# Spline corrections of a Perceiver block's last stage: added to DRAM by indirect accumulating DMAs instead of on the chip

## The edit

`place_last`, the spreading and the additions to `xres` are gone. SyncE stores whole tiles of 512 KB as soon as `base(i)` is done. The matmul that picks each token's scale and extremes now picks a fourth column, the number of its tile; VectorE adds the token's position (`64 * token`) and writes an index. At the end GpSimd waits for the four stores, the indices and `u`, and issues four indirect DMAs, one for each token tile, that add 128 pieces of 16 elements (64 bytes) to the output in DRAM. Two `iota` are new at the start of GpSimd's program.

```diff
--- before.py
+++ after.py
@@ -149,6 +149,8 @@
         lsum = sb("lsum", [P, NT])
         linv = sb("linv", [P, NT])
         got = sb("got", [P, NT, 4])
+        pos = sb("pos", [P, NT])
+        index = sb("index", [P, NT], mybir.dt.uint32)
         rec = sb("rec", [P, 2, NT])
         hmax = sb("hmax", [P, 2])
         hbias = sb("hbias", [P, 4])
@@ -193,7 +195,6 @@
 
         vflat = val[:].rearrange("p t e -> p (t e)")
         nval = NT * SLICE
-        wide = [vflat[:, D:2 * D], raw[:, 0, 0:D], raw[:, 0, D:2 * D], raw[:, 1, 0:D]]
         ubuf = vflat[:, 0:3 * nval].rearrange("p (n i j) -> p n i j", n=3, i=NT)
         ohT = slot[0:TILES, 1, 1, HALF:HALF + NT * P].rearrange("p (i t) -> p i t", i=NT)
 
@@ -242,9 +243,9 @@
         xff_ready, gamma_done = sem("xff_ready"), sem("gamma_done")
         xf_ready, sign_ready = sem("xf_ready"), sem("sign_ready")
         mm_ready, mm_full, mm_taken = sem("mm_ready"), sem("mm_full"), sem("mm_taken")
-        delta_ready, wide_ready, wide_last = sem("delta_ready"), sem("wide_ready"), sem("wide_last")
+        delta_ready, index_ready, scattered = sem("delta_ready"), sem("index_ready"), sem("scattered")
         gath_ready, rows_picked, picked = sem("gath_ready"), sem("rows_picked"), sem("picked")
-        tile_done, stored = [sem(f"tile_done{i}") for i in range(NT)], sem("stored")
+        stored = sem("stored")
 
         block = ctx.enter_context(nc.Block())
 
@@ -429,11 +430,11 @@
             sp.dma_start(gam, gamma.partition_broadcast(P)).then_inc(affine_full, 16)
             sp.dma_start(bet, beta.partition_broadcast(P)).then_inc(affine_full, 16)
 
-            for i, hf in ((0, 0), (0, 1), (2, 0), (1, 0), (2, 1), (3, 0), (1, 1), (3, 1)):
-                sp.wait_ge(tile_done[i], hf + 1)
-                cols = slice(hf * HALF, (hf + 1) * HALF)
-                sp.dma_start(out[i * P:(i + 1) * P, cols], xres[:, i, cols]).then_inc(stored, 16)
-            sp.wait_ge(stored, 16 * 2 * NT)
+            for i in range(NT):
+                sp.wait_ge(base_ready, i + 1)
+                sp.dma_start(out[i * P:(i + 1) * P, :], xres[:, i, :]).then_inc(stored, 16)
+            sp.wait_ge(stored, 16 * NT)
+            sp.wait_ge(scattered, 16 * NT)
 
         @block.gpsimd
         def _(pool):
@@ -442,6 +443,9 @@
             chain.link(nc.gpsimd.memset(ident[:], 0.0))
             nc.gpsimd.affine_select(out=ident[:], in_=ident[:], compare_op=ALU.not_equal, fill=1.0, base=0,
                                     pattern=[[-1, P]], channel_multiplier=1).then_inc(consts_ready, 1)
+            nc.gpsimd.iota(pos[:], [[P * TILES, NT]], base=0, channel_multiplier=TILES,
+                           allow_small_or_imprecise_dtypes=True)
+            nc.gpsimd.iota(gath[:, 3:4], [[0, 1]], base=0, channel_multiplier=1, allow_small_or_imprecise_dtypes=True)
             nc.gpsimd.memset(power[:], -0.5).then_inc(consts_ready, 1)
 
             def rsqrt(k, n):
@@ -547,13 +551,13 @@
             rsqrt(4 * NT - 2, 2 * ((NT - 1) % 2))
             base(NT - 1)
             rsqrt(4 * NT - 1, 2 * ((NT - 1) % 2) + 1)
-            for i in range(2):
-                pool.wait_ge(wide_ready, i + 1)
-                for hf in range(2):
-                    r = xres[:, i, hf * HALF:(hf + 1) * HALF]
-                    nc.gpsimd.tensor_tensor(r, r, wide[i][:, hf * HALF:(hf + 1) * HALF],
-                                            ALU.add).then_inc(tile_done[i], 1)
-                    pool.wait_ge(tile_done[i], hf + 1)
+            pool.wait_ge(stored, 16 * NT)
+            pool.wait_ge(index_ready, 1)
+            pool.wait_ge(delta_ready, 1)
+            slices = out.rearrange("n (t j) -> (n t) j", j=SLICE)
+            for i in range(NT):
+                nc.gpsimd.indirect_dma_start(slices, bass.IndirectOffsetOnAxis(index[:, i:i + 1], 0),
+                                             ubuf[:, 0, i, :], None, compute_op=ALU.add).then_inc(scattered, 16)
 
         @block.scalar
         def _(act):
@@ -844,15 +848,6 @@
                 act.wait_ge(xf_ready, i + 1)
                 nc.scalar.activation(signs, xff, ACT.Sign).then_inc(sign_ready, 1)
 
-            def place_last():
-
-                act.wait_ge(delta_ready, 1)
-                w3 = wide[NT - 1].rearrange("p (t j) -> p t j", t=TILES)
-                for j in range(SLICE):
-                    ins = nc.scalar.activation(w3[:, :, j], onehot[:, NT - 1, :].bitcast(F32), ACT.Identity,
-                                               scale=ubuf[:, 0, NT - 1, j:j + 1])
-                ins.then_inc(wide_last, 1)
-
             for u in range(NU + 2):
                 if u >= HEADS and u < NU and u % HEADS == 13:
                     sign(u // HEADS - 1)
@@ -869,7 +864,6 @@
                 cols = slice(hf * HALF, (hf + 1) * HALF)
                 act.wait_ge(xf_ready, NT + hf)
                 nc.scalar.activation(signs[:, cols], xff[:, cols], ACT.Sign).then_inc(sign_ready, 1)
-            place_last()
 
         @block.vector
         def _(dve):
@@ -1554,7 +1548,9 @@
 
 
             dve.wait_ge(picked, NT)
-            chain.link(V.tensor_copy(got[:, :, 0:3], psum[:, 4, 0:4 * NT].rearrange("p (i n) -> p i n", n=4)[:, :, 0:3]))
+            chain.link(V.tensor_copy(got[:], psum[:, 4, 0:4 * NT].rearrange("p (i n) -> p i n", n=4)))
+            dve.wait_ge(consts_ready, 2)
+            V.tensor_tensor(index[:], got[:, :, 3], pos[:], ALU.add).then_inc(index_ready, 1)
             sc, lo, hi = (got[:, :, n] for n in range(3))
             u, n16 = ubuf[:, 0], ubuf[:, 1]
             wide_in = [P, NT, SLICE]
@@ -1585,22 +1581,6 @@
             chain.link(V.tensor_tensor(u, entries[:, 1, :, :, 0], n16, ALU.mult))
             chain.link(V.tensor_tensor(u, entries[:, 0, :, :, 0], u, ALU.add))
             V.tensor_tensor(u, u, sc.unsqueeze(2).to_broadcast(wide_in), ALU.mult).then_inc(delta_ready, 1)
-            dve.wait_ge(delta_ready, 1)
-
-
-            for i in range(NT - 1):
-                t3 = [P, TILES, SLICE]
-                V.tensor_tensor(wide[i].rearrange("p (t j) -> p t j", t=TILES),
-                                onehot[:, i, :].bitcast(F32).unsqueeze(2).to_broadcast(t3),
-                                u[:, i, :].unsqueeze(1).to_broadcast(t3), ALU.mult).then_inc(wide_ready, 1)
-            for i in (NT - 2, NT - 1):
-                if i == NT - 1:
-                    dve.wait_ge(wide_last, 1)
-                else:
-                    dve.wait_ge(wide_ready, NT - 1)
-                for hf in range(2):
-                    r = xres[:, i, hf * HALF:(hf + 1) * HALF]
-                    V.tensor_tensor(r, r, wide[i][:, hf * HALF:(hf + 1) * HALF], ALU.add).then_inc(tile_done[i], 1)
 
         @block.tensor
         def _(pe):
@@ -2039,7 +2019,7 @@
 
             pe.wait_ge(gath_ready, 1)
             for i in range(NT):
-                nc.tensor.matmul(psum[:, 4, 4 * i:4 * i + 3], ohT[:, i, :].bitcast(F32), gath[:, 0:3], start=True,
+                nc.tensor.matmul(psum[:, 4, 4 * i:4 * i + 4], ohT[:, i, :].bitcast(F32), gath[:], start=True,
                                  stop=True).then_inc(picked, 1)
 
             pe.wait_ge(ht_out, NU)
```

## The computation

```python
xn = layernorm(x) * ln_gamma + ln_beta                  # x here: layernorm of the residual
input_sigs = sign(xf)                                   # 512 x 1024
best_cluster = argmax(input_sigs @ cluster_sigs.T)      # 8 clusters
tile_idx = argmax(where(in_cluster, input_sigs @ tile_sigs.T, -inf))   # 64 tiles
tok_dims = DIMS[tile_idx]                               # 16 columns in a row, of 1024
x_slice = take_along_axis(xf, tok_dims)
u = clip((x_slice - mn) / (mx - mn + 1e-8), 0, 1 - 1e-6)   # mn, mx: extremes of the tile's tokens
gi = int(u * 16)
delta = (bases[tile, j, gi] + slopes[tile, j, gi] * (u - gi / 16) * 16) * output_scale[tile]
out = zeros_like(xf).at[rows, tok_dims].set(delta)      # 16 of 1024 columns of each row
return x + out                                          # x here: layernorm of the residual; the sum is added to the residual
```

## The kernel as it stood

| what | value |
|---|---|
| time, median of 3 runs | 1274.2 us (1273.82 to 1275.33) |
| the profiled execution: time | 1274.3 us |
| the profiled execution: span | 1272.5 us |
| PE busy | 1217.4 us (96%) |
| DVE busy | 772.8 us (61%) |
| ACT busy | 493.7 us (39%) |
| POOL busy | 98.0 us (8%) |
| DMA queues | one dynamic hardware queue (q1), 104.48 MB, and two of instructions |
| written to DRAM | 2.10 MB |

### Its profile

How to read it: one execution, slowest core, us unless ns; L and a number is a source line. 1 busy time by engine, 2 the same in 40 slices (tenths; PEclk the granted TensorE clock), 3 DMA queues, 4 the chain that set the end, 5 groups by cost and what they waited for, 6 DMA issues and landing times.

```text
span 1272.5 us, 14666 instructions
## 1 busy us (share of the span) xinstructions
PE 1217.4 (96%) x5874; PEld 1002.5 (79%) x5874; DVE 772.8 (61%) x1044; ACT 493.7 (39%) x718; POOL 98.0 (8%) x149
## 2 busy tenths in 40 slices
PE   5999999999999999999999999999999999999961
PEld 4888888878888888888888888887888887788750
DVE  5332358875756747657567476534464358568887
ACT  4321234453442443435425434331242145655531
POOL 3000000000000000000000000000010114143322
PEclk8999999999999999999999999999999999999985
DMA  5222032142041231421422313232322010000001
GB/s 203 89 95 81 1 123 85 57 165 100 34 166 66 99 129 38 164 90 45 156 76 90 121 55 114 90 160 99 116 92 108 34 66 33 1 1 1 1 1 66
DMA packets 16580, 105.41 MB, mean 83 GB/s; under 512 B 2176, under 2 KB 2304, under 8 KB 4736
## 3 DMA queue, kind: packets, MB, share of 16 engines
q1 hardware_dynamic: 16512, 104.48, 22.7%
HBM read 102.38 MB, written 2.10 MB: 82 GB/s over the span
## 4 chain that ended last, share of the span: by engine, by line
PE 91%; DVE 5%; ACT 1%; POOL 1%; issue 1%; DMA 0%; DVEq 0%; POOLq 0%
PE psum L1610 52%; PE psum L1754 23%; PE psum L1991 4%; PE psum L1975 3%; PE psum L1707 2%; PE psum L1956 2%; PE psum L1948 1%; PE psum L1955 1%; PE psum L1620 1%; PE psum L1911 0%; PE psum L1645 0%; POOL slot L494 0%; DVE xres L1603 0%; ACT slot L562 0%; DVE xs L1488 0%
## 5 line engine op out<-in xcount | busy, mean ns | idle before, releaser
L1610 PE MATMUL psum<-slot,xT 128*128 128x512 f32 x1776 | 450.4, 391 | 0.9 <-issue 0.9
L1610 PEld LDWEIGHTS psum<-slot,xT 128*128 128x128 f32 x1776 | 332.5, 188 | 69.4 <-issue 1.3
L1610 PE MATMUL psum<-xT,slot 128*128 128x512 f32 x744 | 172.3, 391 | 0.6 <-POOL slot L494 0.6
L1754 PE MATMUL psum<-slot,qT 128*128 128x512 f32 x680 | 163.7, 392 | 2.3 <-DVE slot L1058 1.3
L1610 PEld LDWEIGHTS psum<-xT,slot 128*128 128x128 f32 x744 | 138.9, 188 | 30.0 <-POOL slot L494 1.0
L1754 PEld LDWEIGHTS psum<-slot,qT 128*128 128x128 f32 x680 | 126.5, 188 | 28.9 <-issue 3.3
L1754 PE MATMUL psum<-slot,qs 128*128 128x512 f32 x504 | 118.4, 389 | 0.0
L649 ACT CAST slot<-slot_raw 128x2048 fp32r<-128x2048 f32 x39 | 74.9, 1920 | 100.5 <-PE psum L1610 55.9
L1754 PEld LDWEIGHTS psum<-slot,qs 128*128 128x128 f32 x504 | 94.5, 188 | 19.6
L1610 PE MATMUL psum<-xslot,xT 128*128 128x512 f32 x240 | 93.5, 389 | 0.0
L1058 DVE TENSOR_TENSOR slot<-slot_raw,slot 128x2048 fp32r<-128x2048 f32 x39 | 89.0, 2287 | 4.8 <-ACT slot L649 3.6
(11 more groups left out here) (228 smaller groups left out, 1460.6 us busy)
## 6 DMA issues: line engine op xcount, KB each, us to landing
slot_raw<-in_keys_dram SPq DMA_DIRECT2D x25, 1024.0 KB, 4.8
slot_raw<-in_values_dram SPq DMA_DIRECT2D x17, 1024.0 KB, 4.8
xslot_raw<-in_values_dram SPq DMA_DIRECT2D x15, 1024.0 KB, 4.8
xslot_raw<-in_keys_dram SPq DMA_DIRECT2D x7, 1024.0 KB, 4.9
xres<-in_x_dram SPq DMA_DIRECT2D x8, 512.0 KB, 4.4
raw<-in_wq_dram SPq DMA_DIRECT2D x4, 1024.0 KB, 6.4
raw<-in_wk_dram SPq DMA_DIRECT2D x4, 1024.0 KB, 4.9
raw<-in_wv_dram SPq DMA_DIRECT2D x4, 1024.0 KB, 4.8
```

The lines of the kernel that those rows point to most:

```text
L1610: ins = nc.tensor.matmul(dst, st(a), mov(c), start=first and n == 0, stop=last and n == 2, skip_group_check=shared)
L1754: ins = nc.tensor.matmul(psum[:, bank0 + m, :], q_part(f, a, c, m), half_rows(k_buf(g, (K_LO if b else K_HI)[f]), c), start=first and b == ...
```

## On the chip

Run time stayed within half a per cent, down by 0.25%.

The changed kernel took 1271.3 us in the median (1268.97 to 1272.09, 11 runs) against 1274.19 us (1272.14 to 1275.33, 11 runs): a ratio of 0.9975, 95% interval 0.9965 to 0.9984. It is faster by 2.9 us by the medians. The profiled execution took 1272.09 us, the longest of its kernel, with a span of 1270.3 us.

What follows compares the result with a forecast made beforehand. TensorE bounds the whole kernel, but the end hangs on finished `u`: 1259.1 + 0.3 (index) + 5.6 (issues) + 3.0 (landing) + 0.35 (closing) = 1268.35 against 1272.5, 4.1 us saved, so 1270.1 us, range 1265.5 to 1276.5.

Steps and rivals of the forecast that it cites:

- The stores are free: Last tile's base addition ends at 1234.9, so the stores have 24 us to land and their wait costs nothing.
- 0.3 us for the index: One small VectorE operation ahead of `u`, about 0.3 us with its wait.
- the price of the issues: Four indirect DMAs in a row on GpSimd after `u`, guessed at 1.4 us each, 5.6 us in all.
- a store's issue as 0.92 us: Old tail's eight store issues, 7.39 / 8 = 0.92 us each, the dearer plain issue behind the 1.4 us guess.
- the surplus: Indirect issue on GpSimd guessed half as much again as the dearer plain one, as software finds 128 row addresses.
- 3.0 us of landing: After the last indirect issue: at least a store's 2.1 us, guessed 3.0 with the read and the addition.
- 0.35 to close: From the last landing to the end of the span, 0.35 us, kept from the old kernel.
- the addition's price: Read and addition counted in the landing, guessed 3.0 us against at least 2.1 us for a store.
- The way to the other side: Indirect issues on GpSimd cost 3.3 us each, giving 1277.7 us, slower by 0.3%; slower by over 0.2%: chance 0.18.

## Review

### Why the prediction was right, and where its sum was off

**The result's main cause.** After the 16 corrections of each token are computed, the old kernel needed 13.4 us to its end: it spread them to rows of 1024 and added them, which kept VectorE until 1269.32, 10.2 us after the correction, and stored eight pieces of 256 KB, the last of them issued at 1269.6. The new one needs 10.2 us: GpSimd issues four accumulating DMAs one after another, and the stores of the rows were done long before. That is 3.2 us, and the medians moved by 2.9 (1274.19 to 1271.3 us). With the indirect DMAs left out the kernel took 1261.58 us with a tail of 0.5 us, against 1261.3 expected if nothing else had changed, so everything else in the change, the earlier stores, the index, the fourth picked column and the iotas, together neither gains nor costs more than the 0.3 us between the two, which is within the spread of that kernel's times (1261.23 to 1262.19).

**Where it acts.** The prediction held that TensorE, 96% busy, doesn't matter here and that only the stretch behind the finished correction is replaced. That was right. The change takes 10 us of VectorE's work away (772.8 to 762.7 us busy), and all of it lay in the old tail; the time moves by only 3 because the train of issues, with the way to it and the landing behind it, takes 10.2 us as well.

**The stores are free, the index and the iotas too.** The stores' issues end 24 us before the correction is finished. The prediction charged 0.3 us for the index; it cost nothing, as from the copy of the picked values to the finished correction both traces have 7.19 us. VectorE had waited 0.23 us for the table rows in that stretch, and the index operation fell into that wait.

**The step that was off: the price of the issues.** The prediction took 1.4 us for each of the four, 5.6 us in all. From the start of the first to the end of the last it was 7.35 us: one of 1.79, three of about 1.55, and three gaps of 0.30 between them, which the prediction did not count. Its way to the 1.4 us does not hold either. It took a store's issue as 0.92 us, a row of 7.39 us divided by eight, but that row holds the waits for the additions, and a single store issue took 0.34 us. And it gave the surplus to finding 128 addresses, while with 32 rows in each DMA an issue still took 1.31 us. That 1.4 us lies near the measured 1.55 is luck. The prediction also left out the way from the finished correction to the first issue, 0.94 us. Against that, what follows the last issue was shorter than it thought: 3.0 us of landing and 0.35 to close were predicted, 1.92 us were measured, since the 3.0 us that the DMA view gives from issue to landing are counted from the start of the issue and so include its 1.55 us. (The prediction counted the 2.1 us of the old stores from the end of their issues too.) In sum 9.25 us were predicted behind the correction, the 0.3 us for the index among them, and 10.2 measured. The issues and the lead were 2.7 us too cheap, the landing and the index 1.7 us too dear, and that these errors partly cancel is luck as well. The tails give 3.2 us of gain and the medians 2.9, where 4.1 were predicted.

**The addition was put in the wrong place.** The prediction gave the addition's price to the landing, 0.9 us above that of a store. With a plain write instead of the addition, an issue takes 0.96 us in place of 1.55 and the end comes 0.3 us sooner behind the last issue; the tail falls from 10.2 to 7.6 us. So of the 2.6 us that the addition costs, 2.3 are GpSimd's time in the four issues, the instructions that prepare the transfers, and only 0.3 lie behind the last of them. Nor is it mainly a price by the row, since 32 rows accumulated (1.31 us) are dearer to issue than 128 written (0.96 us). The Trainium skill, in DMA: Bandwidth & Descriptors, section Anatomy of one DMA — SWDGE (gpsimd) path, has a fixed cost of about 2 us for a DMA, most of it the receipt of the write, with a small part for generating the descriptors. Here the issue is no small part: it takes 1.55 us of the 3.0 from issue to landing when accumulating and 0.96 of the 2.1 when writing, for 8 KB of data, and the measurement decides.

**What bounds the new tail.** It is the number of instructions more than rows or data. With 32 rows in each DMA instead of 128 an issue still took 1.31 us; with one DMA instead of four the tail was 4.6 us (one execution), shorter by three steps of 1.86 us. The DMA engines were idle between the four bursts.

**The way to the other side** that the prediction named, issues of 3.3 us for address work or code fetched at first use, didn't come: the first took 1.79 us and the others 1.55. With one more indirect DMA, a gather of 128 pieces from the input some 20 us earlier, the first issue was shorter by 0.17 us and its lead by 0.07.

**How far the sizes can be trusted.** Single executions of both kernels differ by up to 3.2 us, and part of that arises when the granted clock of TensorE rises from 1.2 to 2.4 GHz near 25 us: in the two traces it came about 2 us apart and shifted everything behind it by 0.98 us. The step of each tail is therefore read from the traces, and the medians serve to confirm it.

### What to carry to other kernels

When a sparse correction ends a kernel, storing the dense part early and scattering the correction onto it trades dense spreading and late stores for a train of issues on GpSimd; price that train as the number of indirect DMAs times one issue with its gap (here 1.86 us each when accumulating, 1.26 when writing), plus the lead behind a wait and what follows the last issue until its data has landed (here 0.94 and 1.92 us). Most of an accumulating issue, an estimated 1.2 of 1.54 us, is paid whatever the number of rows, so fewer instructions help, and thinner ones hardly do; more than 128 pieces in one instruction was not tried. An accumulating DMA costs issuing time, not only memory time.

### What the runs showed of the hardware that was not expected

- An accumulating indirect DMA of 128 pieces of 64 bytes keeps GpSimd 1.55 us, a plain one 0.96 us, and an accumulating one of 32 pieces still 1.31 us.
- The packets differ as well: 576 for the four accumulating DMAs, 128 for the four plain ones.
- Between a finished wait and the start of such an issue lay about 0.9 us, where issues in a row follow each other with 0.30 us and an ordinary GpSimd addition behind a wait begins after 0.14 us; an early indirect DMA did not take the 0.9 us away.
